# The last image's expert tokens: normalised by DVE into a buffer of their own

**Trace summary.** The page is one execution under the profiler, slowest core; times in us unless marked ns, Lnnn a source line. Parts: engine busy times, 40 slices in busy tenths (PEclk is TensorE's granted clock), DMA queues, the critical chain, the costliest instruction groups (busy, mean ns, idle before and its releaser), DMA issues. The chain is left out here.

```text
span 2757.7 us, 53360 instructions
## 1 busy us (share of the span) xinstructions
PE 2387.1 (87%) x15666; PEld 2015.2 (73%) x15666; DVE 1915.8 (69%) x4059; ACT 1208.5 (44%) x1760; POOL 1374.7 (50%) x1212
## 2 busy tenths in 40 slices
PE   3778930989996999999999999999994999999945
PEld 0222210657774999999999999999994899999944
DVE  4888986876665666667676677666763688888843
ACT  3664533347771333333333333333331566666622
POOL 1675610646672444455455554455534366676620
PEclk9888965999997999999999999999997999999965
DMA  8442817002126000000000000000000445555458
GB/s 193 119 119 54 324 42 168 7 23 76 68 76 250 10 18 13 13 18 18 18 13 13 18 18 18 12 12 14 14 12 28 142 167 167 166 166 166 140 195 292
DMA packets 89036, 234.50 MB, mean 85 GB/s; under 512 B 20769, under 2 KB 21797, under 8 KB 87904
## 3 DMA queue, kind: packets, MB, share of 16 engines
q1 hardware_dynamic: 60896, 168.09, 20.0%
q10 hardware_dynamic: 10752, 33.04, 3.6%
q0 software_dynamic: 17280, 32.32, 3.2%
HBM read 135.26 MB, written 94.93 MB: 83 GB/s over the span
## 5 line engine op out<-in xcount | busy, mean ns | idle before, releaser
L840 ACT ACTIVATE pt<-ps 128x512 f32<-128x512 f32 x512 | 299.9, 597 | 484.8 <-PE ps L919 470.8
L1941 POOL DMA_INDIRECT slots_x<-xg,sslot x256 | 254.5, 994 | 504.0 <-DVE sslot L1696 367.1
L1120 PE MATMUL ps<-va,pt 128*128 128x129 f32 x4096 | 498.0, 274 | 0.0
L1120 PEld LDWEIGHTS ps<-va,pt 128*128 128x128 f32 x4096 | 480.6, 191 | 3.5
L1966 POOL DMA_INDIRECT y_tok<-ye,ids x284 | 286.7, 1010 | 185.2 <-DVE ye L1775 82.4
L1639 DVE TENSOR_REDUCE nmax<-ps 128x1 f32<-128x1024 f32 x256 | 305.5, 1215 | 14.8 <-PE ps L1131 12.1
L917 PE MATMUL ps<-qt,xt 128*128 128x256 f32 x1024 | 296.5, 290 | 1.5 <-DVE qt L1704 1.4
L919 PE MATMUL ps<-qt,xt 128*128 128x256 f32 x1024 | 289.1, 282 | 0.0
L918 PE MATMUL ps<-qt,xt 128*128 128x256 f32 x1024 | 289.0, 282 | 0.0
L891 ACT ACTIVATE hm<-ps,wr 128x512 f32<-128x512 f32 x284 | 193.7, 690 | 168.1 <-PE ps L919 167.8
L1231 PE MATMUL ps<-w_sb,hm 128*128 128x128 f32 x2272 | 265.1, 275 | 0.0
(11 more groups left out here) (322 smaller groups left out, 5460.2 us busy)
## 6 DMA issues: line engine op xcount, KB each, us to landing
wr<-in_w_rows SPq DMA_DIRECT2D x71, 578.0 KB, 3.7
slots_x<-p SPq DMA_DIRECT2D x81, 288.0 KB, 2.2
xe<-slots_x SPq DMA_DIRECT2D x71, 288.0 KB
xin<-in_x SPq DMA_DIRECT2D x32, 512.0 KB, 3.2
y_tok<-zeros SPq DMA_DIRECT2D x64, 256.0 KB, 2.1
hm<-y_tok SPq DMA_DIRECT2D x32, 512.0 KB, 5.1
out<-ot ACTq DMA_DIRECT2D x32, 512.0 KB, 4.8
xc<-in_x SPq DMA_DIRECT2D x48, 256.0 KB, 5.6
```

The lines of the kernel that those rows point to most:

```text
L840: nc.scalar.activation(pt[:, qq % 2, 2 * kp:2 * kp + 2, :], ps[:, 4 + kp % 2, :].rearrange("p (k n) -> p k n", k=2), ACT.Exp).then_inc(exp ...
L1120: ins = mm(ps[:, 6 + q % 2, 0:C + 1], pt[:, q // 2 % 2, k, q % 2 * P:(q % 2 + 1) * P], va[:, k, :], start=(k == 0), stop=(k == TILES - 1))
L1941: g.indirect_dma_start(slots_x, bass.IndirectOffsetOnAxis(sslot[:, k:k + 1], 0), xg[:, k, :], None, bounds_check=SLOTS - 1, oob_is_err=Fal ...
```

**Starting point.**

| | before |
|---|---|
| time, median of 3 runs | 2749.43 us (2747.86 to 2751.81) |
| the profiled execution | 2759.56 us, span 2757.7 us |
| mean granted TensorE clock | 0.924 |
| busy: PE, DVE, ACT, POOL | 87%, 69%, 44%, 50% |
| attention stage, with its last turn | about 840 to 2121 us |
| expert stage, first transposes to last scatter | about 2138 to 2642 us |
| closing stage | about 2643 to 2758 us |

**Reference program.**

```python
t = _to_tokens(x)
t = t + _L1_attn_ref(_ln_t(t), L1_attn_W_k, L1_attn_W_q, L1_attn_W_v)
t = t + _L1_ffn_ref(_ln_t(t), L1_ffn_gate_w, L1_ffn_gate_b, L1_ffn_w1, ...)

def _ln_t(v, eps=1e-05):
    m = jnp.mean(v, axis=-1, keepdims=True)
    s = jnp.var(v, axis=-1, keepdims=True)
    return (v - m) / jnp.sqrt(s + eps)

def _L1_ffn_ref(h, gate_w, gate_b, w1, b1, w2, b2):
    x = h.reshape(T, D)
    logits = x @ gate_w + gate_b
    probs = jax.nn.softmax(logits, axis=-1)
    idx = jnp.argmax(probs, axis=-1)
    prb = jnp.take_along_axis(probs, idx[:, None], axis=1)[:, 0]
    one_hot = jax.nn.one_hot(idx, E, dtype=jnp.float32)
    pos = (jnp.cumsum(one_hot, axis=0) * one_hot).sum(-1).astype(jnp.int32) - 1
    kept = pos < C
    buf = jnp.zeros((E, C, D)).at[idx, jnp.where(kept, pos, C)].set(x, mode='drop')
    hmid = jax.nn.relu(jnp.einsum('ecd,edf->ecf', buf, w1) + b1[:, None, :])
    ybuf = jnp.einsum('ecf,efd->ecd', hmid, w2) + b2[:, None, :]
    ...
```

**Patch.** The routing of the last image (turn B) uses a new buffer `xg_last` in place of `xg`. Its tokens are normalised by DVE, one operation a tile, and not by POOL in two wide operations. POOL computes the inverse square roots for it in turn B-1, ahead of the sixth of that turn's 8 scatters. POOL no longer waits for the scatters of turn B-1 to land; DVE does so before it writes `sslot` in turn B. To make room, `numbers` lies in `zeros`, and its load is issued after the 64 stores of zeros and no longer with the other weights; DVE waits for it after the last turn, and the three waits at the start of the attention stage count 5 loads in place of 6. POOL also clears the padding of `xg_last` once.

```diff
+        xg_last = as_("xg_last", [P, TILES, ROW])
+        numbers = zeros[:, 0:USED + BLOCKS]
...
+        def rows_of(b):
+            return xg_last if isinstance(b, int) and b == B else xg
...  SyncE
-                               (first[:, :], "first"), (numbers[:, :], "blocks")):
+                               (first[:, :], "first")):
...
             sp.wait_ge(y_zero, 16 * CHUNKS)
+            sp.dma_start(numbers[:, :], d["blocks"]).then_inc(aw_ld, 16)
...  ACT, PE and DVE at the start of the stage
-            act.wait_ge(aw_ld, 6 * 16)
+            act.wait_ge(aw_ld, 5 * 16)
...  PE, turn
-                    transposes("gT", lambda k: xg[:, k, 0:C])
+                    transposes("gT", lambda k: rows_of(b)[:, k, 0:C])
...  DVE, turn
+                if isinstance(b, int) and b == B:
+                    dve.wait_ge(rs_ready, 1)
+                    for k in range(TILES):
+                        ins = ts_(xg_last[:, k, 0:C], token(B - 1, k), mv2[:, k, 0:1], rs2[:, k:k + 1], ALU.subtract, ALU.mult)
+                    ins.then_inc(xg_ready, 1)
...
-                    v.reciprocal(xg[:, :, C + 1], gt[:, 2, :]).then_inc(prob_ready, 1)
+                    v.reciprocal(rows_of(b)[:, :, C + 1], gt[:, 2, :]).then_inc(prob_ready, 1)
                     dve.wait_ge(prob_ready, b)
+                    if isinstance(b, int) and b == B:
+                        dve.wait_ge(scat_st, (B - 1) * TILES * 16)
...  DVE, after the last turn
+            dve.wait_ge(aw_ld, 6 * 16)
...  POOL, turn
-                    normalise(xg, 0, b - 1, mv2, rs2, xg_ready)
-
-                    link(g.tensor_copy(xg[:, :, C], number[:, :]))
+                    if rows_of(b) is xg:
+                        normalise(xg, 0, b - 1, mv2, rs2, xg_ready)
+
+                    link(g.tensor_copy(rows_of(b)[:, :, C], number[:, :]))
...
                     for k in range(TILES):
-                        g.indirect_dma_start(slots_x, bass.IndirectOffsetOnAxis(sslot[:, k:k + 1], 0), xg[:, k, :], None,
+                        if isinstance(b, int) and b == B - 1 and k == 5:
+                            pool.wait_ge(ln2_ready, B)
+                            link(g.tensor_scalar(rs2[:, :], mv2[:, :, 1], LN_EPS, None, ALU.add))
+                            g.tensor_tensor(rs2[:, :], rs2[:, :], mhalf[:, :], ALU.pow).then_inc(rs_ready, 1)
+                        g.indirect_dma_start(slots_x, bass.IndirectOffsetOnAxis(sslot[:, k:k + 1], 0), rows_of(b)[:, k, :], None,
                                              bounds_check=SLOTS - 1, oob_is_err=False).then_inc(scat_st, 16)
-                    if not (isinstance(b, int) and b == B):
+                    if not (isinstance(b, int) and b >= B - 1):
                         pool.wait_ge(scat_st, b * (TILES * 16))
...
+            g.memset(xg_last[:, :, C + 1:ROW], 0.0)
```

More of the change, by code:

```diff
@@ L369, in build @@
         number_i = as_("number_i", [P, TILES], I32)
-        numbers = as_("numbers", [P, USED + BLOCKS])
+        xg_last = as_("xg_last", [P, TILES, ROW])
+        numbers = zeros[:, 0:USED + BLOCKS]
         xn3 = xn[:, :].rearrange("p (t c) -> p t c", c=C)
@@ L408, in build @@
         slot_ready, scat_st = sem("slot_ready"), sem("scat_st")
+        rs_ready = sem("rs_ready")
         bn2_done, route_done = sem("bn2_done"), sem("route_done")
@@ L1081, in _ @@
             tokens(B - 1, 1)
-            pe.wait_ge(aw_ld, 6 * 16)
+            pe.wait_ge(aw_ld, 5 * 16)
             pe.wait_ge(k_free, 1 + B)
@@ L1585, in _ @@
             link(v.memset(ones[:, :], 1.0))
-            dve.wait_ge(aw_ld, 6 * 16)
+            dve.wait_ge(aw_ld, 5 * 16)
             for k in range(2):
```

**Forecast.** The prediction took one unoverlapped chain in the last turn, from xg being ready to the last scatter, as the bound: 6.9 us there plus 0.4 us from the moved load, 7.3 us in sum, giving 2742.0 us, range 2738.5 to 2746.0.

**Effect.** Run time stayed within half a per cent, down by 0.25%.

| | before | after |
|---|---|---|
| time, median | 2752.36 us (2747.86 to 2756.99) | 2745.3 us (2741.84 to 2746.79) |
| ratio | | 0.9975, 95% interval 0.9966 to 0.9984 |
| the profiled execution | 2759.56 us, span 2757.7 us | 2745.98 us, span 2744.2 us |
| mean granted TensorE clock | 0.924 | 0.929 |

The change makes the kernel faster by 0.25% (0.16 to 0.34%), about 7 us. (The median of before is now over more runs than the 2749.43 us shown at first.)

A forecast was written before the change was run, and what follows sets the result against it.

The forecast's parts named there:

- one chain in the last turn: Gate product to last scatter all hang on xg being ready; PE starts 6.9 us sooner and the gain arrives whole.
- The roots: POOL in turn B-1: fifth scatter ends at 2097.02, past the statistics at 2096.48; roots at about 2099.1.
- DVE's operations: Last image's normalising: idle DVE needs 8 operations of at most 0.29 us each, at most 2.3 us.
- The wait for landing: Before sslot is written: three late scatters end near 2103.3 and land long before, so their wait costs nothing.
- The moved load: Start of the attention stage: without the load's issue of 0.43 us, DVE and PE start about 0.4 us sooner.
- The way to the other side: First expert blocks: 1.2 GHz three or four blocks longer eats the gain, about 2752 us; slower given 0.04.
- The level: Whole kernel: 2742.0 us, range 2738.5 to 2746.0; faster beyond 0.2% (5.5 us) 0.74, within 0.22, slower 0.04.

The follow-up runs named there:

- the last turn's part alone: Kernel after, with numbers in its own tile again, loaded with the other weights, and number_i and rden in unused rows of gt: 2747.39 us against 2753.17 us, ratio 0.9978.

**Why the prediction was right.**

The main cause is one chain in the last turn. It was forecast that nothing else runs there for PE, so that time saved ahead of PE's transposes reaches the end whole. From the complete statistics (mean and variance) of the last image's tokens to the transposes it took 11.80 us before and takes 4.81 us after, and behind it the order of work is the same, 29.7 us before and 29.9 after from the transposes to the first block of tokens. The gain of these 7.0 us arrives: measured, the time fell by 0.25% (0.16 to 0.34%), that is 7.1 us between the medians, with 4.4 to 9.4 us inside the interval. With DVE's work done four times over, so that the transposes wait again (11.35 us), the kernel took 0.9999 of before (0.9990 to 1.0008); with the last turn's part alone it took 0.9978 (0.9969 to 0.9988).

- The roots. POOL computes the inverse square roots ahead of the sixth of the 8 scatters that it issues at that time, and no longer behind all of them. It was forecast that the fifth scatter would end just behind the statistics, so that the roots come 2.6 us after them. It ended 0.54 us after them, and the roots came 2094.34 - 2091.76 = 2.58 us after them. With the roots put back behind all 8 scatters, DVE still normalising, statistics to transposes took 8.64 us in place of 4.81, so this is worth 3.8 us, more than half of the gain. It is the cost of issuing three scatters, 1.27 us from one to the next.
- DVE's operations. At most 8 x 0.29 = 2.3 us was forecast; the 8 took 2.14 us, as against 3.9 us for POOL's two wide operations (1.90 and 1.89 us), a gain of 1.75 us in the chain. By these rows the gain is a pass saved: POOL goes over the 128x1024 values twice, DVE once, subtracting and multiplying in one operation per tile, and one pass of POOL (1.90 us) is shorter than DVE's one (2.14 us). A single fused pass on POOL, or DVE's work in wider operations, was not run. The Trainium skill, GPSIMD Engine Reference, "4.1 Engine selection", gives elementwise work with two inputs to VectorE and calls GPSIMD about twice as slow. The nearest pair of single operations in the kernel before, both on 128x1024 values, is DVE's subtraction into `xt` with 1.23 us and POOL's 1.90 us, 1.5 times.
- The wait for landing. Before, POOL waited until the 8 scatters of the image before had landed. With the new buffer alone and POOL doing all the work behind its 8 scatters, statistics to transposes were 10.39 us: 1.4 us less than before. In the kernel before, POOL's first operation (its row is below) starts 2.40 us after it began to issue the last scatter (2099.88 to 2102.28). The Trainium skill, DMA: Bandwidth & Descriptors, "Anatomy of one DMA — SWDGE (gpsimd) path", puts about 2 us of the time of a transfer that GpSimd issues down to a fixed cost, most of it the confirmation of the write; the trace agrees with a median of 2.3 us from issue to landing for these scatters. The wait itself was kept, on DVE ahead of `sslot`, and it was forecast to cost nothing there, as it ends long before that operation's turn. So it was: the last of those scatters starts at 2097.27, `sslot` is written at 2109.04, and no idle time stands before it.
- The moved load. 0.4 us was forecast at the start of the attention stage. DVE's idle time there went from 3.99 to 3.55 us. Moved alone, the load gives 3.61 us and 0.9999 of the time (0.9990 to 1.0009), so it is too small to be seen in the time.
- The way to the other side, 1.2 GHz for longer in the first expert blocks because the stretch before them is shorter, did not come. What got shorter is PE's idle time ahead of the transposes, 6.66 in place of 13.64 us; right ahead of the first block it stayed at 16.49 us before and 16.62 us after. PE's first matmuls at the faster rate (0.39 to 0.41 us in place of 0.63 us) start 6.1 us after the first block's transposes before (2144.14 to 2138.02) and 6.1 us after them in the new kernel (2132.51 to 2126.45). From those transposes to the last scatter it is 503.19 and 503.14 us.
- The level. 2742.0 us was forecast and 2745.3 us measured, 0.7 us below the upper end of the range, though the sum agrees with the difference of the medians to 0.3 us: the forecast took its 7.3 us from 2749.43 us, and before is 2752.36 us by the larger number of runs. 2752.4 - 7.3 = 2745.1 us. Part of this closeness is luck, as the interval of the gain leaves 2.5 us to either side; what bears the sum out are the rows, 6.99 + 0.44 = 7.43 us. That the time would fall by more than 0.2%, given a chance of 0.74, holds for the 0.25% measured, but the interval begins at 0.16% and doesn't settle it.

The first row is POOL's, behind its wait in the kernel before; then come PE's first matmuls at the faster rate, before and after.

```profile
2102.28 0.23 POOL L1917 TENSOR_SCALAR rs<-mv 128x8 f32<-128x8 f32 x1 [1.43 <-DMA slots_x<-xg,sslot]
2144.14 0.41 PE L919 MATMUL ps<-xet,w1p 128*128 128x512 f32 x1
```

```profile
2132.51 0.39 PE L926 MATMUL ps<-xet,w1p 128*128 128x512 f32 x1
```

What stays open: the kernel with the new buffer alone was 0.17% faster (0.07 to 0.26%), where its rows account for 1.8 us or 0.07%. No row explains the difference, and the interval just reaches the 0.07%, so it may be spread. Open too is whether the moved load has a part in the attention stage, whose length was 1255.9 to 1256.9 us in five profiles with the load moved and 1258.2, 1256.2 and 1258.3 us in three with it in its old place.

**What to carry to other kernels.**

In the last turn of a pipeline a wait can stand on the chain that the turns before it hide: in the kernel before, PE waited for POOL's normalised tokens in the last of 32 turns alone (13.64 us). There, look at what stands ahead of a short operation in an engine's queue, not only at the operation: two small operations moved ahead of three scatters gave 3.8 us of 7.0. A buffer of its own for the last turn frees it from the wait on its predecessor's reads, which can then be made where there is slack. And a pair of single profiles can differ by almost as much again as the change is worth (13.5 us here for a change of 7): compare the stretch between two events that the change lies between, and take the total from repeated runs.

**What the runs showed of the hardware.**

PE's transposes took 1.97 us for 8 both after 13.64 us of idle time and after 6.66 us, at a granted clock of 0.50; in the turn before, without such idle time, they took 1.04 us at 1.00. So halving the idle time gave PE no faster clock here.

The point at which the clock comes back moves between executions of one kernel. The stretches at the start of the attention stage: first the kernel before, then its second profile. The columns are the stretch, its length, busy time of PE, PEld, DVE, ACT and POOL, the granted clock, the share of DMA and GB/s.

```profile
870.00:872.00 2.00, 2.00 (x10) 1.81 (x11) 1.17 (x1) 0.12 (x1) 0.00 (x0) 0.50 0.95 353
876.00:878.00 2.00, 2.00 (x12) 2.00 (x12) 1.74 (x9) 0.71 (x2) 0.00 (x0) 0.54 0.92 340
878.00:880.00 2.00, 2.00 (x20) 2.00 (x20) 0.72 (x9) 0.48 (x1) 0.83 (x2) 1.00 0.91 333
```

```profile
870.00:872.00 2.00, 1.66 (x12) 1.07 (x10) 0.33 (x2) 1.02 (x1) 0.00 (x0) 0.81 0.94 346
872.00:874.00 2.00, 0.95 (x8) 0.98 (x9) 1.85 (x2) 0.00 (x0) 0.00 (x0) 1.00 0.91 333
```

2.4 GHz (1.00) is there to stay from about 878 us in the one and about 871 us in the other, though the stage starts only 1.1 us sooner; in the first it had been granted from about 857 to 861 us and was lost again. Counted from the start of the stage it came back for good after 39 to 40 us in two of the eight profiles, this one and that of the last turn's part alone, and these have the attention stages of 1258.2 and 1258.3 us; in the other six it was 33 to 36 us, and 1255.9 to 1256.9. The difference is complete when POOL starts its first scatter: 105.0 and 105.1 us after the start of the stage in those two, 102.7 to 103.7 in the six. So the late clock goes with about 2 us, though no run isolates it. The Trainium skill, TensorE: Matmul & The Clock Gate, "Part 1: The HAM clock gate (the "warmup" mystery)", says that the point of the change varies from run to run of one kernel; the two profiles of the kernel before agree in this.

DVE's normalising and POOL's scatters ran at once without a visible cost. DVE's 8 operations took 2.14 us beside scatters, and 2.13 us in the kernel with the roots behind all 8 scatters, where none ran beside them. The scatter that starts at 2094.53, beside them, took 1.15 us, about as the first of that turn's 8 (1.12 us), and the next 0.98 us.
